# Group norm with linear attention: one chunk per transfer in place of two

### Which function is being tuned?

```python
xf = groupnorm(x, G=32, eps=1e-5).reshape(b, c, n)          # n = 4096
q = einsum('bcn,dc->bdn', xf, Wq) + bq                      # d = 64
k = einsum('bcn,dc->bdn', xf, Wk) + bk
v = einsum('bcn,oc->bon', xf, Wv) + bv
vk = einsum('bcn,bdn->bcd', v, k)
out = x + gamma * einsum('bcd,bdn->bcn', vk, q) + xf
```

### What does the change do?

A transfer holds one chunk of a row group, 32 partitions of 4 KB, where it held two. So there are 16 parts of an image instead of 8, each with semaphores of its own for loads and stores, and twice as many loads and stores. ScalarE's stores, four transfers for each part, stand in 16 places instead of 8 of its program. The wait of SyncE ahead of the small loads is for chunk 10, which was for chunks 10 and 11.

```diff
-    PART = 2
+    PART = 1
     PARTS = G // PART
...
-            sp.wait_ge(s_x[0][PARTS - 3], R * 16)
+            sp.wait_ge(s_x[0][PARTS - 6], R * 16)
...
                 if stores:
                     store(p - 1, 0)
+                    store(p - 1, 1)
                 if not tail:
                     variance_taken(p, 1)
                 if stores:
-                    store(p - 1, 1)
+                    store(p - 1, 2)
+                    store(p - 1, 3)
                 if first:
                     act.wait_ge(s_small, 4 * 16)
                 if not tail:
                     shifts_taken(p)
+                if stores:
+                    store(p - 1, 4)
                 if not tail:
                     bias_taken(p)
                     k_out(p, 0, 0)
                     k_out(p, 0, 1)
                     ksum_taken(p)
                 if stores:
-                    store(p - 1, 2)
+                    store(p - 1, 5)
                 if not tail:
                     kT_taken(p, 0, 0)
+                if stores:
+                    store(p - 1, 6)
+                if not tail:
                     kT_taken(p, 0, 1)
                 if stores:
-                    for g in range(SLOTS0 + 2, SLOTS0 + 8, 2):
-                        store(p - 1, g // PART - 1)
-                        take_out(p - 1, g)
+                    store(p - 1, 7)
+                    take_out(p - 1, 8)
+                    store(p - 1, 8)
+                    store(p - 1, 9)
+                    take_out(p - 1, 10)
+                    store(p - 1, 10)
+                    store(p - 1, 11)
+                    take_out(p - 1, 12)
...
                 if stores:
-                    store(p - 1, PARTS - 2)
+                    store(p - 1, 12)
                 if p + 1 < IMAGES:
                     mean_taken(p + 1, 0)
+                if stores:
+                    store(p - 1, 13)
                 if not tail:
                     kT_taken(p, 1, 1)
                 if stores:
-                    store(p - 1, PARTS - 1)
+                    store(p - 1, 14)
                 if p + 1 < IMAGES:
                     variance_taken(p + 1, 0)
                 if not tail:
                     q_out(p)
+                if stores:
+                    store(p - 1, 15)
```

### What did one profiled run look like?

How to read it: one execution, slowest core, us unless ns; L and a number is a source line. 1 busy time by engine, 2 the same in 40 slices (tenths; PEclk the granted TensorE clock), 3 DMA queues, 4 the chain that set the end, 5 groups by cost and what they waited for, 6 DMA issues and landing times. The chain is left out here.

```text
span 1256.0 us, 25390 instructions
## 1 busy us (share of the span) xinstructions
PE 1149.1 (91%) x10260; PEld 406.6 (32%) x10260; DVE 929.3 (74%) x1139; ACT 291.1 (23%) x579; POOL 645.5 (51%) x1002
## 2 busy tenths in 40 slices
PE   0899999999999999999999999999999999999995
PEld 0333333332333323333333333333333332333331
DVE  5387786868778597786868778696886868778456
ACT  3222212221122222212222222222212222222220
POOL 1317465472746637365462845547365562845534
PEclk9999999999999999999999999999999999999998
DMA  9925858868686896869778695986869778695447
GB/s 276 243 68 148 255 169 265 238 198 241 193 251 192 251 264 188 242 177 261 228 209 256 180 269 168 262 264 180 242 180 264 213 217 251 183 262 168 133 132 268
DMA packets 83172, 271.69 MB, mean 216 GB/s; under 512 B 16752, under 2 KB 16752, under 8 KB 83056
## 3 DMA queue, kind: packets, MB, share of 16 engines
q1 hardware_dynamic: 42096, 135.82, 40.1%
q10 hardware_dynamic: 40960, 134.25, 34.2%
HBM read 135.79 MB, written 134.22 MB: 215 GB/s over the span
## 5 line engine op out<-in xcount | busy, mean ns | idle before, releaser
L648 PE MATMUL ps_p<-X,W_fold 32*128 32x512 f32 x4096 | 500.9, 612 | 11.0 <-POOL W_fold L340 10.9
L876 DVE TENSOR_TENSOR X<-ps_ring,X 128x1024 f32<-128x1024 f32 x201 | 245.0, 1219 | 212.8 <-PE ps_ring L716 212.8
L827 DVE BATCH_NORM_STATS2 bn<-X 128x6 f32<-128x512 f32 x512 | 316.9, 674 | 10.8 <-DMA X<-in_x_dram 10.3
L840 DVE STREAM_TRANSPOSE xT<-X 128x1024 f32<-128x1024 f32 x256 | 303.5, 1219 | 10.0 <-PE ps_S L674 9.8
L361 POOL TENSOR_SCALAR X<-X,scale_a,beta 128x1024 f32<-128x1024 f32 x256 | 301.7, 1193 | 13.7 <-issue 13.7
L648 PEld LDWEIGHTS ps_p<-X,W_fold 32*128 32x128 f32 x4096 | 191.7, 185 | 266.7 <-issue 237.9
L716 PE MATMUL ps_ring<-q_rows,VK 64*32 64x512 f32 x3936 | 268.0, 601 | 10.4 <-DVE X L876 6.4
L674 PE MATMUL ps_S<-xT,kT 128*64 128x512 f32 x1024 | 260.0, 611 | 2.8 <-DVE xT L840 0.7
L368 POOL TENSOR_TENSOR X<-k_rows,X 128x1024 f32<-128x1024 f32 x45 | 106.4, 2364 | 235.3 <-ACT k_rows L501 235.3
L334 POOL TENSOR_TENSOR scale_a<-gvar,minus_half 128x10 f32<-128x10 f32 (+1 forms) x32 | 52.8, 1648 | 127.5 <-ACT gvar L421 127.5
L674 PEld LDWEIGHTS ps_S<-xT,kT 128*64 128x64 f32 x1024 | 56.8, 135 | 151.5 <-issue 83.5
(11 more groups left out here) (73 smaller groups left out, 462.2 us busy)
## 6 DMA issues: line engine op xcount, KB each, us to landing
X<-in_x_dram SPq DMA_DIRECT2D x496, 256.0 KB, 4.4
out_dram<-X ACTq DMA_DIRECT2D x496, 256.0 KB, 4.3
X<-in_x_dram ACTq DMA_DIRECT2D x16, 256.0 KB, 12.9
out_dram<-X SPq DMA_DIRECT2D x16, 256.0 KB, 5.7
X<-in_L_conv_Wv_dram SPq DMA_DIRECT2D x1, 1024.0 KB, 7.2
bv_all<-in_L_conv_bv_dram SPq DMA_DIRECT2D x1, 256.0 KB, 4.3
X<-in_L_conv_Wq_dram SPq DMA_DIRECT2D x1, 128.0 KB, 4.1
X<-in_L_conv_Wk_dram SPq DMA_DIRECT2D x1, 128.0 KB, 6.2
```

The lines of the kernel that those rows point to most:

```text
L648: mm = nc.tensor.matmul(ps_p[:, r, :], W_fold[r * Q:(r + 1) * Q, g, :], X[p % 2][r * Q:(r + 1) * Q, g, h * TN:(h + 1) * TN], start=(g == 0 ...
L827: last = nc.vector.bn_stats(bn[:, g, h, :], X[p % 2][:, g, h * TN:(h + 1) * TN])
L840: nc.vector.transpose(xT[n % XTS][:, :, :].rearrange("p e (g j) -> p e g j", j=Q), xs)\
L876: nc.vector.tensor_tensor(y, out_banks(p, g), y, ALU.add).then_inc(s_done, 1)
```

### How long did it take before?

| | us |
|---|---|
| time, median of 3 runs (lowest to highest) | 1256.34 (1255.93 to 1258.41) |
| the profiled execution's own time | 1257.82 |
| its span | 1256.0 |
| busy: TensorE, VectorE, GpSimd, ScalarE | 1149.1, 929.3, 645.5, 291.1 |
| loads issued by SyncE, 496 of 256 KB: median from issue to landing | 4.4 |
| stores issued by ScalarE, 496 of 256 KB: median from issue to landing | 4.3 |
| GpSimd's addition of a chunk that ScalarE took out (line 368), mean of 45 | 2.364 |
| 16 loads issued by ScalarE from 0.79, in all | 8.06 |
| ScalarE takes the first mean at | 27.37 |

### What happened to the run time?

The kernel now needs 1.0% less time.

The changed kernel took 1243.76 us (median of 4 runs, 1241.23 to 1248.39), the kernel before 1257.36 us beside it: a ratio of 0.9897, 95% interval 0.9875 to 0.9919. It is faster by about 1%, where 1280 us had been forecast.

A forecast was written before the change was run, and what follows sets the result against it. TensorE, busy 91% of the span, was taken to bound the steady state. A loss of 1.5 us in each of 15 images, 22 us, plus some 2 us at the start and an even end gave 1280 us, range 1259 to 1298.

The forecast's parts named there:

- TensorE bounds the steady state: Steady state: TensorE is busy 91% of the span; ScalarE, computing 23% of it, matters only where TensorE waits for it.
- The price of issuing one does not follow its size: Transfer issue: 0.2 KB took 0.47 us, 1 MB 0.43 us, and four ScalarE stores of 256 KB 2.42 us.
- some 20 us more of ScalarE's queue per image: ScalarE's queue: 64 stores issued per image instead of 32, taking some 20 us more.
- the loss of about 1 us that was foreseen there: Before the last take-out: chunk 11 stored until 676.6 us, not 675.65 us, delaying take-out, addition and second-half k_rows about 1 us.
- The store between the shifts and the bias: Four transfers ahead of the bias push it by up to 2.4 us, adding 0.3 to 1.2 us wait through ksum_all.
- strongest way to the other side: ScalarE's queue issues while earlier activations run, hiding all added issues; earlier statistics and last stores remain: 1254 us.
- most other issues fall where ScalarE waits anyway: ScalarE's added issues: most of some 20 us falls in its waits, except at two places in front of TensorE.
- The start: Start: ScalarE issues 32 loads, 8 us more; W_four ends at 29.1 instead of 21.0 us; some 2 us lost.
- The end: End of the run: storing starts one chunk (1.13 us) sooner, paid back in issues and more packets.

### Why was the prediction wrong?

The main cause: three of ScalarE's activations that TensorE waits for came sooner, by which each of 15 periods became about 1.0 us shorter (74.94 to 73.95 us), although ScalarE issues twice as many stores. An image's statistics come in two batches, and the weights are folded from the variance of each. The variance of the next image's first batch stands behind four issues of 128 KB (1.85 us) instead of four of 256 KB (3.18 us), because the last store was moved behind the variance and q; that is 0.5 us of the period. The other two, the last take-out (ScalarE takes a chunk's result out for GpSimd to add) and the variance of the second batch, come sooner because the first chunk of a pair is issued while the second has no result; they are worth some 0.3 us each. With the first chunks of four pairs held for the second the kernel was 5.1% slower than before (1322.21 us), with single stores all in the old places 3.5% slower (1301.36 us), and pairs with only the last two pairs moved took 1252.76 us. The gain needs the single loads too: with loads in pairs the kernel took 1261.3 us.

Point by point:

- That TensorE bounds the steady state, and that ScalarE counts only where TensorE waits for it, was right: TensorE's busy time stayed (1149.1 and 1147.5 us), and the gain is idle time that went.
- "The price of issuing one does not follow its size" is the step that failed first. It was read from two lone loads on SyncE's queue, and the 2.42 us of four stores of 256 KB were carried over to four of 128 KB, some 20 us more of ScalarE's queue per image. The runs showed 9.6 us more (21.0 to 30.7 us): four stores took 2.59 us at 256 KB and 1.81 us at 128 KB, at the median. The first two of four do cost nearly the same at both sizes (322 ns, and 451 and 445 ns); the third and the fourth took 637 and 1002 ns at 256 KB, and 450 and 455 ns at 128 KB. Ahead of the last two take-outs of one image eight issues took 4.09 and 4.04 us; two lots of 2.42 us, as forecast, would have been 4.84 us, and that difference of 0.8 us is most of the loss of about 1 us that was foreseen there.
- The last take-out, that of chunk 12, was to come about 1 us later; it came sooner. The forecast left the take-out ahead of it, that of chunk 10, where it was. The way from that one to the last did become longer, 7.95 us instead of 7.56 us (mean of 15 images). But the take-out of chunk 10 itself began 0.73 us after TensorE had put its chunk out, where it had been 1.47 us: chunk 8 is issued before chunk 9 has its result, so that only the issues of chunk 9 are left to stand ahead of it. Of this gain 0.35 us was left at the last take-out (1.13 instead of 1.48 us after TensorE). With chunks 8 and 10 among those held back, the two take-outs came 2.86 and 3.04 us after TensorE.
- The store between the shifts and the bias was to push the bias by up to 2.4 us and cost 0.3 to 1.2 us. It cost nothing: the wait behind ksum_all is 22.0 us, after 21.9. The issues began while ScalarE was still at work on the shifts, and ended before TensorE had the bias product ready. ScalarE's timeline of the changed kernel:

```profile
634.01 0.70 ACT L435 ACTIVATE beta_dev<-ps_misc 32x4 f32<-32x4 f32 x4
634.61 0.32 ACTq L243 DMA_DIRECT2D out_dram<-X  x1
634.73 0.43 ACT L439 ACTIVATE a_chan<-scale_a 32x4 f32<-32x4 f32 x2
...
635.17 0.42 ACT L439 ACTIVATE a_chan<-scale_a 32x4 f32<-32x4 f32 x2
635.46 0.95 ACTq L243 DMA_DIRECT2D out_dram<-X  x2
636.89 0.26 ACT L445 ACTIVATE b_fold<-ps_misc,b_raw 128x1 f32<-128x1 f32 x1 [1.29 <-PE ps_misc L644]
```

  The queue runs ahead of the engine here: an issue starts at 634.61 us while activations that stand ahead of it run until 635.59 us. The Trainium skill, page "Advanced Engine Details and Errata", section "Sequencer and Instruction Queues", gives ScalarE an instruction queue 8 deep on this chip; the trace agrees in that one issue ran while at least four activations ahead of it were still to finish, and does not show the depth. The prediction's own "strongest way to the other side" was this overlap, and put the time at 1254 us, 10 us more than measured: it had the hiding, but not the activations that come sooner.
- That most other issues fall where ScalarE waits anyway fits the runs, as 9.6 us more of issues per image left TensorE waiting less. But the prediction never asked which activation each place stands ahead of. The variance of the next image's first batch, and the weights that hang on it, are missing from its sum altogether, and they are the largest part of the gain.
- The start was forecast to lose 2 us to ScalarE's longer row of loads. The first mean came at 28.62 instead of 27.37 us, and 1.1 us were left of it at the first product for VK. The end was forecast as even, and is: 33.7 us from the last product for VK in both.
- An issue that waits for its result holds up what stands behind it: before the change the variance of the second batch stood behind a store that waited for its pair's second result (taken at 636.33 us after 5.40 us of idle time that ended with the issue). The Trainium skill, page "DMA: Bandwidth & Descriptors", section "Anatomy of one DMA — SWDGE (gpsimd) path", says of transfers on GpSimd's path that the wait for a semaphore happens on the issuing sequencer, ahead of the transfer; the traces here agree for stores that ScalarE issues.
- The halved transfers did not bind the kernel: between the first and the last product for VK the DMA engines were 75% busy at 218 GB/s before and 71% at 221 GB/s after, and in neither kernel did TensorE itself wait for a load of x. The Trainium skill, page "DMA: Bandwidth & Descriptors", section "Rules for kernel authors", asks for 128 partitions and 1 MiB or more in a transfer for the most bandwidth; no run here had such transfers of x.

What stays open: why the third and the fourth of four stores took longer to issue at 256 KB; no run tested a cause. At the take-outs the early issue and the new places were each needed, and their shares were not taken apart.

### What carries over to other kernels?

Where a compute engine also issues transfers, look at what stands between its last wait and the next operation that the bounding engine needs: issue what can go early in small pieces, and put the last piece behind the operation that is needed, not ahead of it. Change size and place together: small transfers in the old places cost 3.5%, and the new places with pairs gave a third of the gain. When a store moves later, check which load waits for it; a finer load can be what keeps the gain. Take the price of an issue from transfers of its own kind, by their place in the row, and not from a lone one on another queue.

### What did the runs show of the hardware that was not expected?

- Of four stores in a row on ScalarE's queue the first took 322 ns to issue at 128 KB and at 256 KB, the second 445 and 451 ns, the third 450 and 637 ns, the fourth 455 and 1002 ns (medians of the changed kernel and the kernel before). The median of all was 445 and 544 ns, and 445 ns again in all three runs with single stores in other places or with other loads. The issue of a load of x on SyncE took 311 and 312 ns at the two sizes; in the changed kernel one right behind another took 422 ns.
- TensorE's waits cost more than their own length where its clock fell: with the first chunks held back the granted clock was 0.50 from 717 to 720 us, behind waits of 1.51 and 2.00 us, and TensorE's busy time rose from 1147.5 to 1171.3 us over the run.
- A transfer of half the size landed sooner after its issue, but not in half the time: stores 3.5 us after 4.3 us, loads 3.3 us after 4.4 us.
